# Output, query, key and value projections as three f16 products, their weights split in the last cross attention cycles

## What was changed

The projections' weights are scaled and split in two f16 halves by VectorE, two chunks of 128 by 512 at the end of each of ten cross attention cycles, from the twelfth before the last on. The transposed activations are split by ScalarE (high) and VectorE (low), and each f32 product becomes three f16 products. The rotary product and the transposes stay f32. The raw weights lie 4096 columns further in the store, so that wo_x, Wq, Wk and Wv are loaded some cycles later, and the halves take the space of raw weights already split.

```diff
--- before.py
+++ after.py
@@ -67,6 +67,9 @@
 E = 8
 H = 512
 H_SCALE = 16.0
+X_SCALE = 16.0
+Y_DOWN = 1.0 / (KV_SCALE * W_SCALE)
+PROJ_DOWN = 1.0 / (X_SCALE * W_SCALE)
 TOP = 2
 OVER = TOP * T // P - 1
 TILES = E + OVER
@@ -282,7 +285,7 @@
                 at = QT * D
                 free(at)
                 sp.dma_start(k.x, a["x"][0].rearrange("(t p) d -> p t d", p=P)).then_inc(into["x"], 16)
-                at += PAIRS * D
+                at += 2 * PAIRS * D
                 free(at)
                 sp.dma_start(k.wo_x, a["L0_xattn_Wo"].rearrange("(k p) n -> p k n", p=P)).then_inc(into["wo_x"], 16)
                 for n, w in (("Wq", k.w_q), ("Wk", k.w_k), ("Wv", k.w_v)):
@@ -694,6 +697,20 @@
                         set_rows(p + 1, W)
                     weights_low(c)
 
+                def projection_weight(i):
+
+                    name, raw, halves, k = keep.projection_weights[i]
+                    if k == 0:
+                        dve.wait_ge(keep.loaded[name], 16)
+                        if i > 0:
+                            dve.wait_ge(keep.proj_w_split, i)
+                    nc.vector.tensor_scalar(halves[:, k, 0, :], raw[:, k, :], W_SCALE, None,
+                                            ALU.mult).then_inc(keep.proj_w_high, 1)
+                    dve.wait_ge(keep.proj_w_high, i + 1)
+                    nc.vector.scalar_tensor_tensor(out=halves[:, k, 1, :], in0=raw[:, k, :], scalar=W_SCALE,
+                                                   in1=halves[:, k, 0, :], op0=ALU.mult,
+                                                   op1=ALU.subtract).then_inc(keep.proj_w_split, 1)
+
                 def cycle(c):
                     p, j = at_pair(c)
                     if has_m(c):
@@ -707,6 +724,10 @@
                     if has_v(c):
                         values(c, SA[:, 1])
                     row_and_weights(c, SB)
+                    at = 2 * (c - (BLOCKS - 2)) + len(keep.projection_weights)
+                    if 0 <= at < len(keep.projection_weights):
+                        projection_weight(at)
+                        projection_weight(at + 1)
 
                 layer_norm_rows(nc, dve, x, x, stats, mv, rs, ln_step, root, lambda t: (x_loaded[t], 16))
                 w_low(0, 0)
@@ -782,10 +803,11 @@
         sb = lambda name, shape, dt=F32: ctx.enter_context(nc.sbuf_tensor(name, shape, dt))
         sem = lambda name: ctx.enter_context(nc.semaphore(name))
         ident = keep.ident
-        o_all, wo_x, bo, x, xn = keep.o_all, keep.wo_x, keep.bo, keep.x, keep.xn
+        o_all, wo_x, bo, x, xn = keep.o_all, keep.wo_x_halves, keep.bo, keep.x, keep.xn
         o_att = keep.o_att
-        xT = sb("xT", [P, DT, T])
-        w_at = {"Wq": keep.w_q, "Wk": keep.w_k, "Wv": keep.w_v}
+        xT = sb("xT", [P, DT, 2, T], F16)
+        w_at = {"Wq": keep.w_q_halves, "Wk": keep.w_k_halves, "Wv": keep.w_v_halves}
+        w_ready = {"Wq": PAIRS + DT, "Wk": PAIRS + 2 * DT, "Wv": PAIRS + 3 * DT}
         cos, sin, turn = keep.cos, keep.sin, keep.turn
         causal, big_ident = keep.causal, keep.big_ident
         qk = keep.qk
@@ -801,7 +823,9 @@
         stats, mv = sb("stats_t", [P, QT, 6]), sb("mv_t", [P, QT, 2])
         rs = sb("rs_t", [P, 7, QT])
         bank = [ctx.enter_context(nc.psum_tensor(f"bank{i}", [P, 512], F32)) for i in range(8)]
-        oT = o_all.rearrange("p a t n -> p a (t n)")
+        oT = keep.oT_halves
+        o_high, x_high = sem("o_high"), sem("x_high")
+        PRODUCTS = [(0, 0), (0, 1), (1, 0)]
 
         loaded = keep.loaded
         masks_loaded = sem("masks_loaded")
@@ -882,12 +906,13 @@
                     for t in range(QT):
                         i = nc.tensor.transpose(bank[n % 4][:, t * P:(t + 1) * P], o_all[:, n, t, :], ident[:])
                     i.then_inc(o_turned, 1)
-                pe.wait_ge(loaded["wo_x"], 16)
+                pe.wait_ge(keep.proj_w_split, PAIRS)
                 pe.wait_ge(o_turned_out, PAIRS)
                 for t in range(QT):
                     for k in range(PAIRS):
-                        i = nc.tensor.matmul(bank[4 + t][:], oT[:, k, t * P:(t + 1) * P], wo_x[:, k, :],
-                                             start=(k == 0), stop=(k == PAIRS - 1))
+                        for z, w in PRODUCTS:
+                            i = nc.tensor.matmul(bank[4 + t][:], oT[:, k, z, t * P:(t + 1) * P], wo_x[:, k, w, :],
+                                                 start=(k == 0 and z + w == 0), stop=(k == PAIRS - 1 and z == 1))
                     i.then_inc(y_ready, 1)
 
                 pe.wait_ge(ln_step, LN_DONE)
@@ -899,13 +924,15 @@
 
                 for n, (name, m, _) in enumerate(TILES):
                     if m == 0:
-                        pe.wait_ge(loaded[name], 16)
+                        pe.wait_ge(keep.proj_w_split, w_ready[name])
                         pe.wait_ge(loaded["rope"], 48)
                     if n >= 4:
                         pe.wait_ge(rope_done, n - 3)
                     for k in range(DT):
-                        i = nc.tensor.matmul(bank[4 + n % 4][:], w_at[name][:, k, m * P:(m + 1) * P], xT[:, k, :],
-                                             start=(k == 0), stop=(k == DT - 1))
+                        for w, z in PRODUCTS:
+                            i = nc.tensor.matmul(bank[4 + n % 4][:], w_at[name][:, k, w, m * P:(m + 1) * P],
+                                                 xT[:, k, z, :], start=(k == 0 and z + w == 0),
+                                                 stop=(k == DT - 1 and w == 1))
                     i.then_inc(proj, 1)
                     if n >= 1:
                         pe.wait_ge(proj_out, n)
@@ -914,12 +941,13 @@
                 pe.wait_ge(proj_out, 2 * DT)
                 nc.tensor.matmul(bank[(2 * DT - 1) % 4][:], turn[:], qk[:, 2 * DT - 1, :], start=True,
                                  stop=True).then_inc(rotated, 1)
-                pe.wait_ge(loaded["Wv"], 16)
+                pe.wait_ge(keep.proj_w_split, w_ready["Wv"])
                 pe.wait_ge(rope_done, 2 * DT)
                 for t in range(QT):
                     for k in range(DT):
-                        i = nc.tensor.matmul(bank[4 + t][:], xT[:, k, t * P:(t + 1) * P], w_at["Wv"][:, k, :],
-                                             start=(k == 0), stop=(k == DT - 1))
+                        for z, w in PRODUCTS:
+                            i = nc.tensor.matmul(bank[4 + t][:], xT[:, k, z, t * P:(t + 1) * P], w_at["Wv"][:, k, w, :],
+                                                 start=(k == 0 and z + w == 0), stop=(k == DT - 1 and z == 1))
                     i.then_inc(v_ready, 1)
                 pe.wait_ge(v_out, QT)
 
@@ -995,8 +1023,15 @@
 
             @block.scalar
             def _(act):
+                for n in range(PAIRS):
+                    act.wait_ge(o_turned, n + 1)
+                    nc.scalar.activation(oT[:, n, 0, :], bank[n % 4][:], ACT.Copy, scale=KV_SCALE).then_inc(o_high, 1)
                 act.wait_ge(ln_step, LN_VAR)
                 nc.scalar.activation(rs[:, 1, :], rs[:, 0, :], ACT.Sqrt).then_inc(root, 1)
+                for d in range(DT):
+                    act.wait_ge(x_turned, d + 1)
+                    nc.scalar.activation(xT[:, d, 0, :], bank[d][:], ACT.Copy, scale=X_SCALE).then_inc(x_high, 1)
+
                 def high(n):
                     act.wait_ge(rope_done, n + 1)
                     if n >= 2:
@@ -1013,14 +1048,15 @@
 
                 for n, (_, _, slot) in enumerate(TILES):
                     act.wait_ge(proj, n + 1)
-                    nc.scalar.activation(qk[:, slot, :], bank[4 + n % 4][:], ACT.Copy).then_inc(proj_out, 1)
+                    nc.scalar.activation(qk[:, slot, :], bank[4 + n % 4][:], ACT.Copy,
+                                         scale=PROJ_DOWN).then_inc(proj_out, 1)
                     if n >= 1:
                         high(n - 1)
                 high(2 * DT - 1)
                 for t in range(QT):
                     act.wait_ge(v_ready, t + 1)
                     nc.scalar.activation(V[:, t, :, 0:DS], bank[4 + t].rearrange("p (h d) -> p h d", d=DS), ACT.Copy,
-                                         scale=KV_SCALE).then_inc(v_hi, 1)
+                                         scale=KV_SCALE * PROJ_DOWN).then_inc(v_hi, 1)
 
                 def row(n):
                     act.wait_ge(r_ready, n + 1)
@@ -1056,8 +1092,10 @@
             @block.vector
             def _(dve):
                 for n in range(PAIRS):
-                    dve.wait_ge(o_turned, n + 1)
-                    nc.vector.tensor_copy(oT[:, n, :], bank[n % 4][:]).then_inc(o_turned_out, 1)
+                    dve.wait_ge(o_high, n + 1)
+                    nc.vector.scalar_tensor_tensor(out=oT[:, n, 1, :], in0=bank[n % 4][:], scalar=KV_SCALE,
+                                                   in1=oT[:, n, 0, :], op0=ALU.mult,
```

(28 more changed lines are left out.)

## The computation

```python
    # cross attention, 16 heads of 64
        attn = jax.nn.softmax(sim, axis=-1)
        out = jnp.einsum('bhij,bhjd->bhid', attn, v)
        out = out.transpose(0, 2, 1, 3).reshape(B, Nq, INNER_DIM)
        return out @ Wo + bo
...
    # self-attention, 16 heads of 32
        q = (x @ Wq.T).reshape(B, S, H, Dh).transpose(0, 2, 1, 3)
        k = (x @ Wk.T).reshape(B, S, H, Dh).transpose(0, 2, 1, 3)
        v = (x @ Wv.T).reshape(B, S, H, Dh).transpose(0, 2, 1, 3)
        q = _rope_embed(q)
        k = _rope_embed(k)
...
    x = x + _L0_xattn_ref(_layernorm(x, axis=-1), ctx_768, ...)
    x = x + _L0_attn_ref(_layernorm(x, axis=-1), ...)
    x = x + _L0_ffn_ref(_layernorm(x, axis=-1), ...)
```

## The kernel as it stood

| what | us |
|---|---|
| median of the runs | 1955.21 |
| span of the profiled execution | 1955.0 |
| TensorE busy in it | 1829.4 |
| ScalarE, VectorE, GpSimd busy | 1327.1, 1218.0, 1196.5 |
| one query or key tile on ScalarE: evacuation, high half, spread | 0.60, 0.63, 2.5 |
| one query or key tile on VectorE: rotary, low half, spread | 2.0, 0.68, 1.18 |

### Profiler output for the unedited kernel

How to read it: one execution, slowest core, us unless ns; L and a number is a source line. 1 busy time by engine, 2 the same in 40 slices (tenths; PEclk the granted TensorE clock), 3 DMA queues, 4 the chain that set the end, 5 groups by cost and what they waited for, 6 DMA issues and landing times. The chain is left out here.

```text
span 1955.0 us, 56065 instructions
## 1 busy us (share of the span) xinstructions
PE 1829.4 (94%) x24009; PEld 1306.5 (67%) x24009; DVE 1218.0 (62%) x1912; ACT 1327.1 (68%) x1676; POOL 1196.5 (61%) x603
## 2 busy tenths in 40 slices
PE   6879999999999999999999999999999988867898
PEld 3447777777777777777777777777767764345676
DVE  6986667666766676667666666666651123667752
ACT  5647776777677767776777777777778860677653
POOL 4537776777677767676777777777788980023112
PEclk9989999999999999999999999999999999988999
DMA  7300000000000000000000000000002200053324
GB/s 231 108 5 2 6 6 2 2 6 6 2 2 6 6 2 6 6 2 2 6 6 2 2 6 2 2 2 2 2 2 88 63 3 22 22 194 112 80 34 55
DMA packets 35457, 54.63 MB, mean 28 GB/s; under 512 B 3072, under 2 KB 19072, under 8 KB 35216
## 3 DMA queue, kind: packets, MB, share of 16 engines
q1 hardware_dynamic: 32528, 46.08, 7.3%
q0 software_dynamic: 2688, 4.98, 2.0%
HBM read 43.97 MB, written 6.03 MB: 26 GB/s over the span
## 5 line engine op out<-in xcount | busy, mean ns | idle before, releaser
L322 POOL TENSOR_TENSOR pl<-p,ph 128x1024 f16<-128x1024 f32 x512 | 1083.5, 2137 | 407.3 <-ACT ph L566 407.0
L638 DVE TENSOR_REDUCE cmx<-slot 128x2 f32<-128x1024 f32 x512 | 623.6, 1223 | 255.0 <-PE slot L370 254.6
L559 ACT ACTIVATE p<-slot 128x1024 f32<-128x1024 f32 x512 | 496.3, 1021 | 251.0 <-PE slot L386 250.9
L566 ACT ACTIVATE ph<-p 128x1024 f16<-128x1024 f32 x512 | 510.8, 1049 | 0.0
L411 PE MATMUL pv<-vt,ph 128*128 128x129 f16 x3072 | 387.8, 222 | 6.3 <-POOL pl L322 3.6
L413 PE MATMUL pv<-vt,pl 128*128 128x65 f16 x3072 | 371.0, 193 | 0.0
L411 PEld LDWEIGHTS pv<-vt,ph 128*128 128x128 f16 x3072 | 277.3, 97 | 112.0 <-issue 88.7
L359 PE MATMUL slot<-w_hl,store 128*128 128x128 f16 x4608 | 299.1, 219 | 0.3 <-ACT p L559 0.3
L359 PEld LDWEIGHTS slot<-w_hl,store 128*128 128x128 f16 x4608 | 276.3, 98 | 5.7 <-ACT p L559 0.7
L413 PEld LDWEIGHTS pv<-vt,pl 128*128 128x128 f16 x3072 | 279.1, 98 | 0.0
L347 PE MATMUL slot<-store,w_hl 128*128 128x256 f16 x1980 | 251.9, 273 | 0.3
(11 more groups left out here) (237 smaller groups left out, 2103.7 us busy)
## 6 DMA issues: line engine op xcount, KB each, us to landing
store<-in_ctxT SPq DMA_DIRECT2D x32, 384.0 KB, 3.6
store<-in_L_ffn_w_in SPq DMA_DIRECT2D x8, 1024.0 KB, 10.5
store<-in_L_ffn_w_out SPq DMA_DIRECT2D x8, 1024.0 KB, 12.7
store<-in_L_xattn_Wo SPq DMA_DIRECT2D x1, 2048.0 KB, 10.2
store<-in_L_xattn_Wq SPq DMA_DIRECT2D x2, 896.0 KB, 9.0
w_raw<-in_wk_pairs SPq DMA_DIRECT2D x8, 192.0 KB, 2.4
w_raw<-in_wv_pairs SPq DMA_DIRECT2D x8, 192.0 KB, 2.4
p<-in_x SPq DMA_DIRECT2D x4, 256.0 KB, 3.1
```

The costliest lines, as they stand in the source:

```text
L322: nc.gpsimd.tensor_tensor(PL[:, k % P_RING], p32[:, k % P32_RING], ph[:, k % P_RING], ALU.subtract).then_inc(pl_ready, 1)
L559: nc.scalar.activation(p32[:, k % P32_RING], W[:].rearrange("p h n -> p (h n)"), ACT.Exp, scale=EXP_SCALE).then_inc(exp_done, 1)
L566: nc.scalar.activation(ph[:, k % P_RING], p32[:, k % P32_RING], ACT.Copy).then_inc(ph_ready, 1)
L638: nc.vector.tensor_reduce(cmx[:, p % 2, :, 2 * (b % 2) + unit % 2, b // 2], W[:], X_AXIS, ALU.max).then_inc(m_red, 1)
```

## On the chip

New time over old: 1.0064, so slower.

The changed kernel takes 1971.24 us (median of six runs) against 1956.7 us for the kernel before on the same occasions: ratio 1.0064 (95% interval 1.0051 to 1.0077), so it is slower by about 0.6%. The profiled executions span 1969.5 and 1955.0 us.

The account below looks back on a forecast made before the run. Late cross attention was taken as bound by TensorE in a loop with GpSimd, the projections by TensorE alone. 1955.2 us - 12.7 us for projections + 4.5 us for splits = 1947 us, range 1942 to 1951.5 us.

Parts of the forecast that it names:

- The gain from the projections: Output, query, key and value projections: three f16 products for each f32 product give back 12.7 us together.
- The cost of the splits: Ten cross attention cycles: VectorE's splits lengthen each by 0.45 us, 4.5 us in all.
- The step that failed: Cross cycles: a 1.23 us split lengthened GpSimd's pair from 4.2 to 4.53 us, so 0.26 us per us.
- The idle time of VectorE: Ten cross cycles: about 2.4 us of SBUF work each fits inside VectorE's idle time.
- The strongest way to the other side: Cross cycles: VectorE's scalings stop GpSimd entirely, further cycles stretch over 1.7 us each, 1959 us; slower had chance 0.04.
- The output projection: Behind cross attention: thirty-two products give back 6.4 us, less 0.7 us for an extra ScalarE step: 5.7 us.
- The extra step through ScalarE: Ahead of the output projection's first product: an added ScalarE step costs 0.7 us.
- Queries and keys: Query and key tiles: 0.4 us gained for seven tiles, 1.7 us for the first two, less 0.7 us: 3.8 us.
- The forecast gain on the way to the first tile: First two query and key tiles: 1.7 us gained, less 0.7 us for the second extra step.
- Values: Value projection: its 16 products give back 3.2 us.

## Review

### Why the prediction was wrong

The prediction said 1947 us and faster; 1971 us was measured, slower by 0.6%. The gain from the projections was put at 12.7 us and was 12.3 us. The cost of the splits (the forty VectorE operations that split the weights in ten cross attention cycles) was put at 4.5 us. It was 28.7 us in the profiled execution, and 26.0 us when the forty operations alone were added to the kernel before. That one term has the wrong size by six times, and it turned the sign.

**Main cause.** A VectorE operation that reads SBUF only does not run beside GpSimd's subtraction here. It starts, is held until the subtraction under way has ended, and only then runs. Splits of 0.42 and 0.69 us so took up to 2.34 and 2.62 us, four in a row held VectorE for 9.6 us of a cycle of 4.57 us, the value halves that VectorE makes behind them in its queue came late, and TensorE stood 20.1 us ahead of its scores. With the weight operand of each split read from PSUM, and nothing changed in the splits' number and order, all forty took 0.68 to 0.69 us, the stretch from the first split to the end of cross attention kept its length (55.3 against 55.2 us, where the changed kernel has 83.9), and the kernel took 1941.3 us against 1958.2 us. With the splits reading SBUF again and GpSimd's subtraction cut from 1024 to 64 columns in the last 13 cycles they were again short (0.53 and 0.69 us at most), and the change gained 13.5 us over the kernel before with the same cut. This agrees with the Trainium skill, "SBUF — State Buffer", section "Who interferes with whom": VectorE and GpSimd share one pair of SBUF ports as an exclusive lock, which VectorE needs for an operation with two SBUF inputs (the low half) and for a single-input operation in its two-port mode (the high half); the second to start fully blocks. That the mode is why the high half is held is the skill's account; the runs show that it is held, at 0.42 us unheld from SBUF and 0.68 us from PSUM.

The profile tells such a wait badly: it stands inside the duration, as busy time, and not as idle time with a releaser. Only the spread of durations of one form shows it (least/median/most ns of the two kinds of split in the changed kernel):

```profile
L707 DVE TENSOR_SCALAR store<-store x20: 411/884/2343, 1548.5 to 1619.1; 128x512 f16<-128x512 f32 x20
```

```profile
L710 DVE SCALAR_TENSOR_TENSOR store<-store x20: 691/1592/2619, 1550.8 to 1619.5; 128x512 f16<-128x512 f32 x20
```

**The step that failed.** The prediction took a split already in the kernel, 1.23 us long beside a pair of GpSimd subtractions (two make a cycle) that had grown from 4.2 to 4.53 us, as VectorE's own work that slows GpSimd by 0.26 us per us, and multiplied. The line of these splits in the kernel before (least/median/most ns) had the answer:

```profile
L597 DVE SCALAR_TENSOR_TENSOR w_hl<-w_raw,w_hl x16: 551/1234/1748, 10.4 to 1347.4; 128x384 f16<-128x384 f32 x16
```

The least, 551 ns, is the operation's own work, at 10.4 us, before GpSimd's first subtraction. The most, 1748 ns, stands at 98.6 us beside a GpSimd subtraction of 1.64 us that makes the context's low halves. The 1.23 us near 1347 us was 0.55 us of work and nearly 0.7 us of being held, ending 0.4 us behind the first subtraction of the pair. The party that loses most is VectorE, the one in front of the critical values, and it lost up to 1.9 us on one operation, nearly a whole GpSimd operation of 2.1 us, on the high half of 0.42 us as on the low half of 0.69 us. There were 16 such splits in the whole kernel, in cross attention never two less than eight cycles apart, and the one at 1347 us had idle VectorE time around it. The change puts four into each of ten cycles in which GpSimd is busy for 4.23 of 4.57 us.

**The idle time of VectorE.** The prediction said that 2.4 us of splits a cycle lie inside VectorE's idle time. That was right as a count of work: with the splits reading PSUM 2.7 us a cycle fit without lengthening the stretch. It did not hold for work that has to wait for GpSimd.

**The strongest way to the other side.** The prediction named VectorE's scalings stopping GpSimd entirely, with 1959 us: the two engines do exclude each other, but not with GpSimd as the one that pays. GpSimd's operation rose from 2131 to 2259 ns in these cycles; both halves were held, and VectorE was the one that paid.

**The output projection.** Forecast -5.7 us, measured -6.7 us, from the reciprocal that ends cross attention to the last addition of the output projection: three f16 products took 0.65 us where one f32 product took 0.86 us. The extra step through ScalarE, put at 0.7 us, cost 0.1 us: from the reciprocal to the last evacuation of the transposed output it was 10.1 us against 10.0 us.

**Queries and keys.** Forecast -3.8 us, measured -2.2 us, from that addition to the last rotary tile. The tiles behind the first gave what was counted: they went from 4.29 us to 3.86 us apart, since ScalarE (0.60 + 0.63 + 2.55 us) and VectorE (2.0 + 0.68 + 1.18 us) now set the pace, 3.0 us from first to last. The forecast gain on the way to the first tile did not come: the stage from the addition to the first rotary tile grew from 19.4 to 20.2 us, for TensorE ran at half clock longer. The granted clock of the changed kernel (the value ahead of the DMA share) was still half, 1.2 GHz, while it formed the first tile:

```profile
1674.00:1678.00 4.00, 2.58 (x7) 0.89 (x7) 1.36 (x2) 0.60 (x1) 0.00 (x0) 0.50 0.00 0
1678.00:1682.00 4.00, 4.00 (x16) 1.69 (x15) 0.00 (x0) 0.60 (x1) 0.00 (x0) 0.80 0.00 0
```

In the run whose splits read PSUM it was full, 2.4 GHz, at the same point of the program:

```profile
1646.00:1650.00 4.00, 2.59 (x14) 1.10 (x13) 1.38 (x2) 0.68 (x2) 0.00 (x0) 1.00 0.00 0
```

There the stage took 18.2 us. In both, TensorE had stood still during the layer norm before. With the full clock the stage gains 1.3 us on the kernel before, close to the 1.0 us forecast; the first tile at half clock is worth 2.1 us. Why one execution gets its clock back earlier than another was not tried.

**Values.** Forecast -3.2 us, measured -3.4 us, from the last rotary tile to the last value half.

### What to carry to other kernels

Ahead of putting VectorE work under a busy GpSimd, ask what memory its operands come from: with all inputs in SBUF an operation lost up to 1.9 us here, nearly a full GpSimd operation, and with one input in PSUM it lost nothing. Compare least and median duration of one form in the profile; the spread of 551/1234/1748 ns was a wait in disguise, and a price read from the median must not be multiplied. If such work has to be done, a place where GpSimd is idle was cheaper even though the work stood bare: 8.4 us there against 26 us under the cross cycles.

### What the runs showed that was not expected

The loss is uneven: while VectorE lost up to 1.9 us on an operation, GpSimd's pairs of 4.22 us took between 4.40 and 4.90 us. GpSimd is held too, but by short operations: with its subtraction cut to 64 columns, it took 0.53 us instead of 0.31 us where it started inside a split. And the loss feeds TensorE's clock: in the changed kernel the granted clock fell where TensorE had waited for the values, at the lowest to a mean of 0.58 over five us, as in this stretch:

```profile
1590.00:1595.00 5.00, 5.00 (x47) 3.06 (x44) 1.20 (x4) 3.27 (x4) 0.20 (x1) 0.58 0.02 3
```

In the kernel before it was 1.00 from 1560 to 1600 us. The whole stretch from the first split to the reciprocal, before and after (length, then TensorE's busy time and records first; the granted clock stands ahead of the DMA share):

```profile
1550.74:1605.98 55.24, 52.10 (x818) 37.37 (x813) 9.44 (x23) 42.79 (x45) 50.47 (x24) 1.00 0.01 2
```

```profile
1548.49:1632.37 83.88, 60.54 (x817) 41.53 (x813) 61.53 (x63) 43.37 (x45) 53.53 (x24) 0.85 0.08 24
```

For the same products TensorE was busy 8.4 us longer, at a granted clock of 0.85 instead of 1.00, and idle 20.2 us longer. So the 28.7 us are some 20 us of standing still for the values and some 8.4 us of products formed at a low clock behind each stop.
